# A graph layer with an expert layer behind it: VectorE's one-hot comparisons in pieces of 240 and 512 columns, and the maximum subtracted from the scores in PSUM

## What was changed

The comparison that makes `relT`, 120 x 2048 in bf16, is cut into four instructions of 512 columns. Each of the two comparisons that make `onehot`, 128 x 960 to float32, is cut into four of 240. The subtraction of the maximum reads the scores from the PSUM bank in place of their copy in SBUF, and TensorE then waits, before it writes the next scores, for this subtraction in place of the copy.

```diff
+    HW = 2
...
                     if k:
-                        pe.wait_ge(score_kept, i)
+                        pe.wait_ge(diff_done, i)
...
                     dve.wait_ge(rel_loaded[q], turns * 32 + 32)
-                    dve.tensor_scalar(relT[q][0:TP, :], relT[q][0:TP, :], iota_p[0:TP, 0:1], None,
-                                      ALU.is_equal).then_inc(onehotT_ready, 1)
+                    for c in range(CH):
+                        r = relT[q][0:TP, c * EC:(c + 1) * EC]
+                        ins = dve.tensor_scalar(r, r, iota_p[0:TP, 0:1], None, ALU.is_equal)
+                    ins.then_inc(onehotT_ready, 1)
...
-                    dve.tensor_tensor(Dm, S[:, HALO:HALO + EC], fm[:, HALO:HALO + EC], ALU.subtract).then_inc(diff_done, 1)
+                    dve.tensor_tensor(Dm, score_bank, fm[:, HALO:HALO + EC], ALU.subtract).then_inc(diff_done, 1)
...
-                    a = half * TC // 2
-                    dve.tensor_tensor(onehot[:, a:a + TC // 2, :],
-                                      iota_bf[:, 0:TP].unsqueeze(1).to_broadcast([P, TC // 2, TP]),
-                                      rel_col[:, bass.ds(i * TC + a, TC // 2)].unsqueeze(2).to_broadcast([P, TC // 2, TP]),
-                                      ALU.is_equal).then_inc(hot_ready, 1)
+                    for a in range(half * TC // 2, (half + 1) * TC // 2, HW):
+                        ins = dve.tensor_tensor(onehot[:, a:a + HW, :],
+                                                iota_bf[:, 0:TP].unsqueeze(1).to_broadcast([P, HW, TP]),
+                                                rel_col[:, bass.ds(i * TC + a, HW)].unsqueeze(2).to_broadcast([P, HW, TP]),
+                                                ALU.is_equal)
+                    ins.then_inc(hot_ready, 1)
```

## The computation

```python
feat_src = (h @ Wsrc.T + bsrc).reshape(N, 8, 32)
feat_dst = (h @ Wdst.T + bdst).reshape(N, 8, 32)
feat_val = (h @ Wval.T + bval).reshape(N, 8, 32)
e = silu(feat_src[src] + feat_dst[dst])
score = einsum('ehf,xhf->eh', e, attn)
smax = segment_max(score, dst, num_segments=N)
a = exp(score - smax[dst])
denom = segment_sum(a, dst, num_segments=N)
msg = feat_val[src] * (a / denom[dst])[:, :, None]
h_upd = segment_sum(msg, dst, num_segments=N)
```

## The kernel as it stood

| | |
|---|---|
| median of 3 runs | 2083.26 us (2078.39 to 2084.53) |
| the profiled execution's own time | 2082.97 us |
| span of the profile | 2081.2 us |
| TensorE matmul busy | 1713.1 us (82%) |
| GpSimd busy | 1279.7 us (61%) |
| VectorE busy | 1201.9 us (58%), 2543 instructions |
| ScalarE busy | 886.1 us (43%) |
| mean granted TensorE clock | 0.933 |

### Its profile

How to read it: one execution, slowest core, us unless ns; L and a number is a source line. 1 busy time by engine, 2 the same in 40 slices (tenths; PEclk the granted TensorE clock), 3 DMA queues, 4 the chain that set the end, 5 groups by cost and what they waited for, 6 DMA issues and landing times.

```text
span 2081.2 us, 35470 instructions
## 1 busy us (share of the span) xinstructions
PE 1713.1 (82%) x11069; PEld 1256.9 (60%) x11069; DVE 1201.9 (58%) x2543; ACT 886.1 (43%) x1711; POOL 1279.7 (61%) x1250
## 2 busy tenths in 40 slices
PE   5996689988998999989989999863599999989800
PEld 3554356665665665656666666642489888888700
DVE  4454356666675665757667676659934333333356
ACT  2443244554554554545445554530034333333323
POOL 2644777777777777777777777702745544444314
PEclk9999899999999999999999999985699999999955
DMA  9544877888888888888888888813052444774496
GB/s 259 168 136 138 260 226 224 247 238 237 237 239 234 247 238 235 244 234 243 235 246 241 249 235 246 207 39 69 1 177 70 124 145 133 230 234 157 124 197 172
DMA packets 200506, 406.70 MB, mean 195 GB/s; under 512 B 38299, under 2 KB 115531, under 8 KB 200235
## 3 DMA queue, kind: packets, MB, share of 16 engines
q0 software_dynamic: 79312, 253.70, 42.1%
q1 hardware_dynamic: 89410, 100.14, 17.2%
q10 hardware_dynamic: 31641, 51.05, 9.1%
HBM read 353.54 MB, written 54.44 MB: 196 GB/s over the span
## 4 chain that ended last, share of the span: by engine, by line
PE 43%; POOL 15%; issue 13%; DMA 11%; DVE 9%; ACT 3%; SPq 3%; ACTq 1%; POOLq 0%; DVEq 0%
POOL mem L823 14%; PE psum L1013 9%; PE psum L1178 8%; PE psum L1189 7%; DMA mem<-sv_table,idx 6%; PE psum L969 5%; PE psum L974 4%; PE psum L936 3%; PE psum L986 2%; SPq L727 2%; DMA mem<-y_table,token_rows 2%; DMA mem<-in_w 2%; DVE mem L2152 2%; ACT L1289 1%; PE psum L938 1%
## 5 line engine op out<-in xcount | busy, mean ns | idle before, releaser
L823 POOL DMA_INDIRECT mem<-sv_table,idx x848 | 889.0, 1048 | 264.8 <-issue 258.4
L1013 PE MATMUL psum<-mem 128*120 128x264 f32 x1696 | 421.3, 392 | 0.8 <-DVE mem L1730 0.8
L1319 ACT ACTIVATE mem<-psum 128x1024 f32<-128x1024 f32 x212 | 217.2, 1024 | 380.7 <-PE psum L974 380.1
L969 PE MATMUL psum<-mem 120*128 120x512 bf16 x1272 | 318.9, 387 | 18.1 <-DVE mem L1684 18.1
L1013 PEld LDWEIGHTS psum<-mem 128*120 128x120 f32 x1696 | 298.4, 186 | 53.2 <-issue 1.0
L974 PE MATMUL psum<-ident,mem 128*128 128x128 f32 x1696 | 229.4, 279 | 55.2 <-DMA mem<-sv_table,idx 55.2
L974 PEld LDWEIGHTS psum<-ident,mem 128*128 128x128 f32 x1696 | 201.5, 144 | 111.8 <-DMA mem<-sv_table,idx 78.9
L1691 DVE TENSOR_TENSOR_SCAN mem<-mem 128x640 f32<-128x640 bf16 x53 | 79.9, 1508 | 310.1 <-ACT mem L1329 310.1
L1720 DVE TENSOR_TENSOR mem<-mem,psum 128x1024 f32<-128x1024 f32 x212 | 244.4, 1214 | 1.8
L889 POOL DMA_INDIRECT results<-mem,result_rows x114 | 112.7, 989 | 208.4 <-DVE mem L2183 163.2
L1178 PE MATMUL psum<-mem 128*128 128x128 f32 x1824 | 226.2, 277 | 7.6 <-DMA mem<-in_w 5.0
(11 more groups left out here) (244 smaller groups left out, 2158.3 us busy)
## 6 DMA issues: line engine op xcount, KB each, us to landing
mem<-in_w SPq DMA_DIRECT2D x78, 512.0 KB, 5.6
mem<-rel_rows ACTq DMA_DIRECT2D x53, 480.0 KB, 6.0
mem<-sv_table,idx POOLq DMA_INDIRECT x848, 4.1
sv_table<-mem SPq DMA_DIRECT2D x53, 240.0 KB, 2.5
d_table<-mem SPq DMA_DIRECT2D x53, 180.0 KB, 2.1
mem<-d_table ACTq DMA_DIRECT2D x53, 180.0 KB, 7.6
mem<-mask_rows ACTq DMA_DIRECT2D x212, 40.1 KB
mem<-results SPq DMA_DIRECT2D x8, 840.0 KB, 18.4
```

Source lines behind the costliest of these rows:

```text
L823: pool.indirect_dma_start(ring[b][:, j, 0:2 * D], None, sv_table, bass.IndirectOffsetOnAxis(idx[b][:, j:j + 1], 0)).then_inc(gathered[b][c ...
L969: pe.matmul(z[:, kk, :], fdp[q][0:TP, m * D + kk * P:m * D + (kk + 1) * P], relT[q][0:TP, c * EC:(c + 1) * EC], start=(m == 0), stop=False)
L1013: ins = pe.matmul(acc_bank[0:TP, 0:ACC], onehot[:, j, :], ring[b][:, j, D:SLOT], start=(j == 0), stop=(j == TC - 1))
L1319: act.activation(ring[b][:, c * J:(c + 1) * J, 0:D].rearrange("p j (k e) -> p j k e", k=KB), zT[c % 2].rearrange("p k (j e) -> p j k e", j ...
```

## On the chip

The kernel now needs 0.76% less time.

The changed kernel takes 2068.58 us (median of 9 runs, 2054.95 to 2073.61) against 2083.26 us (9 runs, 2073.68 to 2088.03). The ratio is 0.9924, with a 95% interval of 0.9902 to 0.9946: it is faster by about 0.8%. The profiled execution has a span of 2066.8 us, at a mean granted clock of 0.931 (0.933 before), so 14.4 us less than before's span.

What follows compares the result with a forecast made beforehand. GpSimd's gathers and TensorE were taken to share the edge stage's bound. Savings of 0.8 us a tile made 43 us in 53 tiles, of which 27 were counted to show: 2056 us, range 2036 to 2081.

Steps and rivals of the forecast that it cites:

- That VectorE holds the gathers: Edge stage: a gather, 0.95 us undisturbed, is held until a VectorE instruction with operands in SBUF alone ends.
- The comparisons: The 960-column comparisons in pieces of 240: of 0.47 us hold, twice a tile, 0.15 to 0.2 stays; saves 0.55 us.
- the subtraction: Edge stage, maximum's subtraction: reading its operand from PSUM takes away its hold on a gather, saving 0.27 us a tile.
- the 2048-column bf16 comparison: The comparison for `relT`, cut into pieces of 512 columns: counted as saving nothing.
- The give-back: Edge stage: gather time saved shows until TensorE's 55.2 us of waits for rows are used up; 27 of 43 us counted.
- The cost on VectorE: Nine more VectorE instructions a tile at some 0.1 us each; not what TensorE waits for.
- the rival: Pieces follow too closely, gathers stay shut out, messages come 0.9 us a tile later, a third shows: 2098 us; slower 0.07.

## Afterwards

### Why the prediction was right, and where a step of it was wrong

The forecast was 2056 us (2036 to 2081), faster with a chance of 0.77. Measured were 2068.58 us, a gain of 0.8%: direction and range held, the gain was forecast at 27 us and came out at about 15. That the time fell into the range is in part luck: one forecast saving was none, and holds that I hadn't counted took back about half of the rest.

**The main cause** of the gain is that a gather, issued on GpSimd, is held while VectorE runs an instruction with both operands in SBUF, and that the two 960-column comparisons of each tile, in pieces of 240, end sooner for it. An undisturbed gather takes 0.949 us, and I call a hold what it takes beyond. The holds behind these comparisons fell from 44.1 to 7.9 us, summed over the 848 gathers of the edge stage. With these pieces alone the kernel took 2068.59 us against 2084.97, ratio 0.9922, which is the whole gain.

**That VectorE holds the gathers, as forecast, was right.** I said that a gather costs 0.95 us undisturbed, even beside VectorE's product with a PSUM operand, and is held to the end of an instruction that has its operands in SBUF alone. When both scans of the changed kernel were replaced by halves that read PSUM (which leaves out the right maxima), the gathers inside them took 0.95 us, the 55 us of holds behind the scans were gone, and the kernel took 2046.88 us. The Trainium skill, page "SBUF — State Buffer", section "Who interferes with whom", has the rule that a VectorE instruction with two SBUF inputs contends with a GpSimd instruction that reads SBUF, and that one with at most one such input doesn't; the traces here agree (0.82 us from the comparison's end to the gather's end, 0.95 us in all beside a PSUM operand). The same section infers that `tensor_tensor` doesn't stall descriptor generation; for these indirect gathers, whose indices lie in SBUF, the measurement differs (1.42 us against 0.95), and it decides.

**The comparisons were sized too low.** I forecast 0.55 us a tile, 29 us; measured were 36.2 us of holds. Neighbouring pieces overlap, but a gather gets in between them: what was left is at most 0.26 us for one gather, and 7.9 us in all where I had left 0.15 to 0.2 us twice a tile.

**The step that failed is the subtraction.** I took 0.27 us a tile, 14 us, for it, because it ran beside a gather of 1.22 us. That gather was held by the second of the two scans for the maximum, which ended 0.75 us ahead of the gather's end, just as in every other hold behind a scan. With the subtraction from PSUM alone the kernel took 2084.16 us against 2084.97, and the gather stayed at 1.22 us. No gather begins inside the subtraction, so whether it could hold one from SBUF isn't shown. The overlap in the timeline was no evidence; the fixed interval from an end to an end was.

**The term that was missing is the first scan.** With 0.8 us less of holds a tile, I took it that the other gathers stay as they were. They moved, since each begins 1.25 us after the last, and one that in many tiles had slipped past the first scan (up to 0.04 us into it) or met it late now begins, in 36 of 53 tiles, 0.07 to 0.6 us into it and waits for its end: 17.9 us of such holds became 41.0 us. So the holds fell by 21.4 us and not by 43. What gave the effect away is the 2048-column bf16 comparison, which I had counted as nothing, cut into four pieces alone: that took 6.1 us of its own holds off and made the kernel slower, 2102.8 us, ratio 1.0085, because the others rose by 30 us (44.1 to 59.4 behind the uncut comparisons, 17.9 to 32.5 behind the first scan).

**The give-back was sized about right, for the wrong reason in part.** I counted that 27 of 43 us show. Measured, from the first gather to the last tile's scores: 16.1 of 21.4. I had reasoned that TensorE sets the pace once gathers run ahead. Inside the hardware loop it nearly does so already before the change: of the 55.2 us for which it waits for gathered rows only 7.0 lie there, and 0.6 are left after. In every pass of both kernels four of the six tiles take 20.2 us (20.4 at most), and the two at the loop's return take about 22 to 25 and 26 to 28 us, in which the gathers catch up. Part of this is a stall of TensorE at the loop's return in which it waited for nothing that the profile shows, 20.8 us in five times in the changed kernel; its cause was not tried. With scans that read PSUM, which takes some 31 us more of the loop's holds away, the loop's five passes took 649.5 us against 650.5. More holds do cost there: with the bf16 comparison alone in pieces the loop took 667.5 us, against 652.3 before. The gain lies ahead of the loop (8.7 us) and behind it (5.6 us).

**The cost on VectorE** was forecast at 0.9 us a tile, 48 us, and as no limit to TensorE. Busy time rose by 43.4 us, and VectorE still idles 281 us before its first scans (310 before). The price of the rival was added up slightly off (a third of 48 us on 2083 is 2099 and not 2098), which changes nothing. This strongest rival, that pieces follow so closely that a gather is shut out as long as before, is refuted by the gather of 0.98 us inside the cut comparison.

### What to carry to other kernels

Where GpSimd issues indirect gathers back to back and they pace a stage, list each gather that is longer than the median and look for the VectorE instruction whose end lies a fixed time before its end: that one holds it, and not the one that merely overlaps. Long instructions with both operands in SBUF are then worth cutting, or reading one operand from PSUM, and it pays to begin with the longest (here the scans of 1.5 us, 55 us of holds after the change; no version whose scans read PSUM and give the right maxima was timed). Two periodic streams with a common mark have a rhythm: removing one hold moves all later gathers, so a change of this kind is measured, part by part, and not summed from the rows.

### What the runs showed that I had not expected

- Cutting a 0.75 us bf16 instruction into four that span 1.14 us made the kernel 0.85% slower. It moved the gathers: in the tile looked at, one came to lie 0.10 us after a comparison's start (held 0.93 us) and one 0.22 us after a scan's start (held 1.09 us).
- The border is sharp: in the kernel before a gather that begins up to 0.042 us after the first scan isn't held at all, and one that begins 0.044 us after it pays the whole scan (2.20 us in all).
- The time from VectorE's end to the held gather's end is nearly a constant, with a spread of a few ns: 0.75 us behind both scans, 0.82 us behind the 960-column comparisons and a 256-column addition alike.
- The uncut bf16 comparison can also meet a gather that already runs. In the kernel with only the 960-column comparisons in pieces it began 0.12 to 0.25 us into 36 gathers, and each ended 0.12 us behind it (0.99 to 1.12 us). Where it began 0.59 to 0.81 us into a gather it was VectorE that mostly waited: the comparison took up to 0.96 us in place of 0.75 and ended 0.51 to 0.52 us behind the gather.
